# Spectrum products with real and imaginary parts on the partitions, one turning fewer, and the input loaded a second time

### Which function is being tuned?

```python
xn = _layernorm(x)
x = x + _L0_attn_ref(xn, ...) + _L0_ffn_ref(xn, ...)      # x is L0_attn_u, (2, 2048, 128)
# in _L0_attn_ref, after a projection and a depthwise convolution of three taps:
h = _hyena_filter(L, D, w1, b1, w2, b2, filt_bias, filt_decay)
n_fft = 2 * L
for n in range(ORDER):
    v_fft = jnp.fft.rfft(v, n=n_fft, axis=-1)
    h_fft = jnp.fft.rfft(h[n], n=n_fft, axis=-1)
    y = jnp.fft.irfft(v_fft * h_fft, n=n_fft, axis=-1)[..., :L]
    v = y * x[:, n]
return v.transpose(0, 2, 1) @ w_out.T + b_out
...
xn = _layernorm(x)
x = x + _L1_attn_ref(xn, ...) + _L1_ffn_ref(xn, ...)
```

### What does the change do?

- The 16-point table `TURNF` is now the stationary operand: one matmul of 512 columns for each group in place of four of 128. Real parts land on partitions 0 to 63, imaginary ones on 64 to 127.
- A step's product is then three VectorE operations: one 128x512 with the real parts of the filter (`HRE`, on both halves of the partitions), and two 64x512 with its imaginary parts (`HIM`, negated on the upper half) whose output lies on the other half of the partitions. GpSimd joins with one 128x512 addition, in place of two of 128x256.
- `turn_y` and ScalarE's copy behind it are gone: the sum is the stationary operand of `rows_back` as it is.
- The filter's spectrum is kept differently: ScalarE copies the real half, a DMA on ScalarE's queue (four of 512 KB) copies it to the other 64 partitions (`ld_half`), and VectorE writes the imaginary half twice, as it is and negated.
- `HIM` takes the place of `X`. So `X` is loaded a second time, 4 x 512 KB, on SyncE's queue, behind the zero fill and the stores; GpSimd adds the bias to it at q = 16, the first step of convolution 1.
- The zero fill waits until all of `ld_half` has landed.
- The router's second turning moves from the middle of `spread(1, ...)` to the filter's first group, with a bank of its own.

```diff
--- before.py
+++ after.py
@@ -195,7 +195,8 @@
 
 
         BATCHES = [view(rG + T * D * n, B, NI, D) for n in range(3)]
-        H = view(rH, 2, NGR, 4 * NI)
+        HALF_P = P // 2
+        HRE = view(rH, NJ, CH)
 
         Z, ZGROUP = view(rA, NGR, 2, NI, 4), view(rA, NGR, P)
 
@@ -205,10 +206,8 @@
         MI = view(rI, NI, 2, P)
 
         ZT = view(rY, 2, CH)
-        T1 = view(rY + 1024, 2, GPB, 2, 4 * NI)
-        T2 = view(rY + 2048, 2, GPB, 2, 4 * NI)
-        YS, YGROUP = view(rY + 3072, 2, GPB, 2, 4 * NI), view(rY + 3072, 2, GPB, P)
-        YT = view(rF + 4096, CH), view(rH + 8192, CH)
+        T1 = view(rY + 1024, 3, CH)
+        T2 = view(rY + 2560, 2, CH)
 
         WRES = view(rH + 4096, 3 * OD + E0)
         rB = rH + 4096 + 3 * (OD + E0)
@@ -243,6 +242,9 @@
         W1S = view(small + 4 * D, FH, parts=EMB)
         W2S = view(small + 4 * D + FH, 2 * D, parts=FH + 1)
         WOUT = view(small + 6 * D + FH, D)
+        HIM = [view(at, CH) for at in (*range(rX, rX + 8 * CH, CH), rY + 7 * CH, small, rH + 16 * CH, rF + 8 * CH,
+                                       *range(s0, s0 + 4 * CH, CH))]
+        assert len(HIM) == NJ and T * D == 8 * CH and s0 + 4 * CH <= rI + 6528 and 2 * 2 * D == CH
 
         SCO, COR, RNK, WGT3 = (view(s0 + 8 * P + NI * 8 * n, NI, 8) for n in range(4))
         WGT = view(s0 + 8 * P + NI * 24, NI * 8)
@@ -407,6 +409,8 @@
         h_dec = sem("h_dec")
         h_ready = [sem("h_ready_even"), sem("h_ready_odd")]
         spec_in = sem("spec_in")
+        spec_re = sem("spec_re")
+        ld_half = sem("ld_half")
 
         s1_mm = sem("s1_mm")
         s1_in = sem("s1_in")
@@ -415,8 +419,6 @@
         d_mm = sem("d_mm")
         prod_in = sem("prod_in")
         y_in = sem("y_in")
-        ti_mm = sem("ti_mm")
-        ti_in = sem("ti_in")
         di_mm = sem("di_mm")
         w_in = sem("w_in")
         s3_mm = sem("s3_mm")
@@ -630,6 +632,7 @@
             sp.wait_ge(res_out, T)
             sp.dma_start(MI, dft_i).then_inc(ld_dft, 16)
             sp.wait_ge(fill_set, 4)
+            sp.wait_ge(ld_half, 16 * (NJ // 4))
             to = xrows.rearrange("(p n r) d -> p n r d", p=P, n=ZPARTS)
             for n in range(ZPARTS):
                 sp.dma_start(to[:, n], ZERO.unsqueeze(1).broadcast_to((P, XROWS // P // ZPARTS, RW)))\
@@ -640,6 +643,9 @@
                   .then_inc(st_wexp, 16)
             sp.wait_ge(st_wexp, 32)
 
+            sp.wait_ge(prod_in, NJ)
+            for n in range(4):
+                sp.dma_start(X[:, 8 * n:8 * n + 8, :], x[:, 8 * n:8 * n + 8, :]).then_inc(ld_x[n], 16)
             sp.wait_ge(gated, NI // 2)
             for dst, src in ((UP1, w_up), (WAT, w_at)):
                 sp.dma_start(dst, src).then_inc(ld_w1, 16)
@@ -769,25 +775,18 @@
                 pool.wait_ge(h_dec, j + 1)
                 filter_bias(nc.gpsimd, j).then_inc(h_ready[0], 1)
 
-            pool.wait_ge(s1_mm, NI)
-            pool.wait_ge(ln_xn[0], normed_by(0, NCH))
-            pool.wait_ge(ln_xn[1], normed_by(1, NCH))
-            for n in range(NCH):
-                ins = nc.gpsimd.tensor_tensor(out=X[:, TPC * n:TPC * (n + 1), :], in0=X[:, TPC * n:TPC * (n + 1), :],
-                                              in1=BOUT.unsqueeze(1).broadcast_to((P, TPC, D)), op=ALU.add)
-            ins.then_inc(bout_in, 1)
-
             for q in range(2 * NJ):
                 if q == NJ:
+                    for n in range(NCH):
+                        pool.wait_ge(ld_x[n // 2], 32)
+                        xs = X[:, TPC * n:TPC * (n + 1), :]
+                        ins = nc.gpsimd.tensor_tensor(out=xs, in0=xs, in1=BOUT.unsqueeze(1).broadcast_to((P, TPC, D)),
+                                                      op=ALU.add)
+                    ins.then_inc(bout_in, 1)
                     pool.wait_ge(gated, NI // 2)
                     nc.gpsimd.memset(WB1[:, :, :], 0.0).then_inc(pool_set, 1)
                 pool.wait_ge(prod_in, q + 1)
-                if q >= 2:
-                    pool.wait_ge(ti_mm, q - 1)
-                s = q % 2
-                nc.gpsimd.tensor_tensor(out=YS[:, s, :, 0, :], in0=T1[:, s, :, 0, :], in1=T2[:, s, :, 1, :],
-                                        op=ALU.subtract)
-                nc.gpsimd.tensor_tensor(out=YS[:, s, :, 1, :], in0=T1[:, s, :, 1, :], in1=T2[:, s, :, 0, :],
+                nc.gpsimd.tensor_tensor(out=T1[:, q % 3, :], in0=T1[:, q % 3, :], in1=T2[:, q % 2, :],
                                         op=ALU.add).then_inc(y_in, 1)
 
             for n, (whole, hi, lo) in enumerate(((GW0, GWH0, GWL0), (UW0, UWH0, UWL0))):
@@ -950,12 +949,18 @@
                     act.wait_ge(d_mm, J - 1)
                 nc.scalar.activation(ZT[:, J % 2, :], PS[J % 2], ACT.Copy).then_inc(t_in, 1)
 
-            def turned_y(q):
-
-                act.wait_ge(ti_mm, q + 1)
-                if q >= 2:
-                    act.wait_ge(di_mm, q - 1)
-                nc.scalar.activation(YT[q % 2], PS[4 + q % 2], ACT.Copy).then_inc(ti_in, 1)
+            def filter_re(j):
+
+                act.wait_ge(d_mm, j + 1)
+                if j == 0:
+                    act.wait_ge(rt_w, 2)
+                nc.scalar.activation(HRE[0:HALF_P, j, :], PS[2 + j % 2][0:HALF_P, :], ACT.Copy).then_inc(spec_re, 1)
+
+            def filter_half(n):
+
+                act.wait_ge(spec_re, 4 * (n + 1))
+                act.dma_start(HRE[HALF_P:P, 4 * n:4 * (n + 1), :], HRE[0:HALF_P, 4 * n:4 * (n + 1), :])\
+                   .then_inc(ld_half, 16)
 
             def back_rows(q):
 
@@ -967,18 +972,22 @@
             router0_exp(1)
             for i in range(NI):
                 spread_copy(i)
+            turned_z(0)
             for j in range(NJ):
-                turned_z(j)
+                if j + 1 < NJ:
+                    turned_z(j + 1)
+                if j and j % 4 == 0:
+                    filter_half(j // 4 - 1)
+                filter_re(j)
+            filter_half(NJ // 4 - 1)
             for c in range(2):
                 for i in range(NI):
                     spread_copy(NI * (c + 1) + i)
-                for step in range(NJ + 4):
+                for step in range(NJ + 3):
                     if step < NJ:
                         turned_z(NJ * (c + 1) + step)
-                    if 0 <= step - 3 < NJ:
-                        turned_y(NJ * c + step - 3)
-                    if 0 <= step - 4:
-                        back_rows(NJ * c + step - 4)
+                    if 0 <= step - 3:
+                        back_rows(NJ * c + step - 3)
 
             for n, (whole, hi) in enumerate(((GW0, GWH0), (UW0, UWH0))):
                 if n == 0:
@@ -1267,7 +1276,7 @@
                     normalise(wgt, cor, red, red2, 1e-20, NI).then_inc(rt_w, 1)
                 if step == 8:
                     dve.wait_ge(rt_tr, n + 1)
-                    nc.vector.tensor_copy(WTT[:, n, :], PS[0][:, 0:P]).then_inc(rt_out, 1)
+                    nc.vector.tensor_copy(WTT[:, n, :], PS[(0, 6)[n]][:, 0:P]).then_inc(rt_out, 1)
 
 
             for t in range(T):
@@ -1332,9 +1341,12 @@
                 router0(1, step)
             for j in range(NJ):
                 dve.wait_ge(d_mm, j + 1)
-                nc.vector.tensor_copy(H[:, :, GPB * j:GPB * (j + 1), :].rearrange("p r g c -> p g r c"),
-                                      bank(2 + j % 2, GPB, 2, 4 * NI)).then_inc(spec_in, 1)
-            router0(1, 8)
+                im = PS[2 + j % 2][HALF_P:P, :]
+                nc.vector.tensor_copy(HIM[j][0:HALF_P, :], im)
+                nc.vector.tensor_scalar(out=HIM[j][HALF_P:P, :], in0=im, scalar1=-1.0, scalar2=None, op0=ALU.mult)\
+                  .then_inc(spec_in, 1)
+                if j == 1:
+                    router0(1, 8)
 
             def residual(j):
 
@@ -1362,17 +1374,20 @@
             def spectrum_products(q):
 
                 c, j = divmod(q, NJ)
+                at = NJ // 2 * c + j % (NJ // 2)
                 dve.wait_ge(d_mm, NJ + q + 1)
                 if q == 0:
                     dve.wait_ge(spec_in, NJ)
+                    dve.wait_ge(ld_half, 16 * (NJ // 4))
                 if q >= 2:
                     dve.wait_ge(y_in, q - 1)
-                xs = bank(2 + q % 2, GPB, 2, 4 * NI)
-                first = NGR // 2 * c + GPB * j % (NGR // 2)
-                for part, dst in ((0, T1), (1, T2)):
-                    h = H[:, part, first:first + GPB, :].unsqueeze(2).broadcast_to((P, GPB, 2, 4 * NI))
-                    ins = nc.vector.tensor_tensor(out=dst[:, q % 2], in0=xs, in1=h, op=ALU.mult)
-                ins.then_inc(prod_in, 1)
+                if q >= 3:
+                    dve.wait_ge(di_mm, q - 2)
+                zs, top, low = PS[2 + q % 2], slice(0, HALF_P), slice(HALF_P, P)
+                nc.vector.tensor_tensor(out=T1[:, q % 3, :], in0=zs, in1=HRE[:, at, :], op=ALU.mult)
+                nc.vector.tensor_tensor(out=T2[top, q % 2, :], in0=zs[low, :], in1=HIM[at][low, :], op=ALU.mult)
```

(42 more changed lines are left out.)

### Where does the old version spend its time?

The page is one execution under the profiler, slowest core; times in us unless marked ns, Lnnn a source line. Parts: engine busy times, 40 slices in busy tenths (PEclk is TensorE's granted clock), DMA queues, the critical chain, the costliest instruction groups (busy, mean ns, idle before and its releaser), DMA issues.

```text
span 631.8 us, 11489 instructions
## 1 busy us (share of the span) xinstructions
PE 573.0 (91%) x3698; PEld 508.0 (80%) x3698; DVE 408.1 (65%) x1090; ACT 308.1 (49%) x567; POOL 300.4 (48%) x296
## 2 busy tenths in 40 slices
PE   5899999999999999999999898998898898999850
PEld 2879988989988899878888787787677677888740
DVE  6858996415421444334454788799877888676776
ACT  4470335456643566144366655746765733554310
POOL 5620036016510455246433358748547777777450
PEclk9999999999999999999999999999999999999985
DMA  7350099999999750233322223311412322333517
GB/s 224 128 231 36 2 211 144 145 141 136 142 142 145 154 192 1 67 77 88 97 81 62 62 78 95 95 34 40 139 36 76 89 69 69 102 88 90 176 40 264
DMA packets 80321, 67.71 MB, mean 107 GB/s; under 512 B 6965, under 2 KB 73078, under 8 KB 79463
## 3 DMA queue, kind: packets, MB, share of 16 engines
q1 hardware_dynamic: 75798, 57.85, 45.0%
q0 software_dynamic: 4320, 8.92, 4.2%
q10 hardware_dynamic: 146, 0.21, 0.1%
HBM read 34.05 MB, written 32.91 MB: 106 GB/s over the span
## 4 chain that ended last, share of the span: by engine, by line
PE 57%; issue 14%; DVE 11%; POOL 10%; ACT 4%; DMA 3%; POOLq 0%; SPq 0%; ACTq 0%; DVEq 0%
PE banks L1691 7%; PE banks L1693 7%; PE banks L1692 7%; PE banks L1802 6%; PE banks L1821 4%; PE banks L1909 3%; PE banks L2062 3%; PE banks L1791 3%; POOL expert_rows L818 3%; POOL arena L848 3%; PE banks L1777 2%; PE banks L1776 2%; PE banks L1812 2%; PE banks L2047 2%; DMA arena<-result_rows 1%
## 5 line engine op out<-in xcount | busy, mean ns | idle before, releaser
L833 POOL DMA_INDIRECT result_rows<-arena x71 | 68.5, 965 | 30.1 <-issue 18.3
L818 POOL DMA_INDIRECT expert_rows<-arena x64 | 63.3, 988 | 26.5 <-issue 17.5
L848 POOL TENSOR_TENSOR arena<-arena 128x512 f32<-128x512 f32 x32 | 42.5, 1327 | 67.3 <-DVE arena L1525 67.2
L1374 DVE TENSOR_TENSOR arena<-banks,arena 128x512 f32<-128x512 f32 x64 | 41.2, 686 | 49.8 <-PE banks L1802 49.2
L1525 DVE TENSOR_TENSOR arena<-banks,arena 128x512 f32<-128x512 f32 x48 | 33.0, 688 | 48.2 <-PE banks L1693 36.3
L1909 PEld LDWEIGHTS banks<-arena 128*128 128x128 f32 x384 | 48.7, 191 | 8.9 <-POOL arena L848 6.3
L788 POOL TENSOR_TENSOR arena<-arena 128x256 f32<-128x256 f32 x32 | 23.3, 727 | 68.0 <-DVE arena L1374 67.8
L1909 PE MATMUL banks<-arena 128*128 128x128 f32 x384 | 51.4, 277 | 3.9 <-POOL arena L848 3.8
L1802 PE MATMUL banks<-arena 128*128 128x128 f32 x384 | 50.9, 276 | 0.8 <-ACT arena L951 0.8
L1802 PEld LDWEIGHTS banks<-arena 128*128 128x128 f32 x384 | 46.6, 192 | 1.5 <-ACT arena L951 1.5
L1100 ACT ACTIVATE arena<-banks 128x512 f32<-128x512 f32 x48 | 28.7, 598 | 38.4 <-PE banks L1693 32.4
(11 more groups left out here) (278 smaller groups left out, 1653.6 us busy)
## 6 DMA issues: line engine op xcount, KB each, us to landing
expert_rows<-arena SPq DMA_DIRECT2D x12, 1430.0 KB, 31.0
arena<-expert_weights SPq DMA_DIRECT2D x64, 128.0 KB, 3.4
arena<-expert_rows SPq DMA_DIRECT2D x71, 65.0 KB, 1.9
arena<-result_rows SPq DMA_DIRECT2D x8, 512.0 KB, 5.9
arena<-in_x SPq DMA_DIRECT2D x4, 512.0 KB, 6.6
arena<-in_dft_f SPq DMA_DIRECT2D x1, 2048.0 KB, 9.4
normed_hi<-xnt_hi SPq DMA_DIRECT2D x1, 2048.0 KB, 6.6
normed_lo<-xnt_lo SPq DMA_DIRECT2D x1, 2048.0 KB, 11.1
```

The source lines that it names most:

```text
L818: pool.indirect_dma_start(out=xrows, out_offset=bass.IndirectOffsetOnAxis(ap=SLOT[:, k, t:t + 1], axis=0), in_=XNF[:, t, :], in_offset=Non ...
L833: pool.indirect_dma_start(out=yrows, out_offset=bass.IndirectOffsetOnAxis(ap=DEST[:, i, n:n + 1], axis=0), in_=YB[:, i % YBUFS, n, :], in_ ...
L848: nc.gpsimd.tensor_tensor(out=AM0[slot % 2], in0=AM0[slot % 2], in1=WB0[:, m, :], op=ALU.mult).then_inc(weighted, 1)
L1374: ins = nc.vector.tensor_tensor(out=dst[:, q % 2], in0=xs, in1=h, op=ALU.mult)
```

### How long did it take before?

| what | value |
|---|---|
| median of 3 runs | 633.33 us (633.19 to 634.04) |
| profiled execution | 633.59 us, span 631.8 us |
| granted TensorE clock, mean | 0.985 |
| busy PE / DVE / ACT / POOL | 573.0 / 408.1 / 308.1 / 300.4 us |
| filter spectrum (`turn_z`, `spectrum`, J below 16) | 99.9 to 121.8 us, 1.33 us a group |
| convolution 0, steps to last `rows_back` | 137 to 181 us |
| convolution 1, steps to last `rows_back` | last group's matmuls start up to 254.0 us |
| VectorE, one 128x512 product from PSUM | 686 ns (two a step) |
| DMA engines busy, 95 to 205 us | 90% or more in each slice, 139 to 154 GB/s in most |

### What was expected?

The prediction took SyncE's queue to bound the kernel: convolution 1's last addition comes 50 us later, less 1 us for the shorter tail, so 633.3 + 49 = 682 us, with a range of 672 to 694 us.

### What happened to the run time?

New time over old: 1.0885, so slower.

The changed kernel takes 690.55 us (median of 10 runs, 688.27 to 694.09) where the kernel before took 634.38 us (10 runs). The ratio is 1.0885, with a 95% interval of 1.0852 to 1.0917: slower by 56 us. The profiled execution took 688.69 us, its span is 686.9 us (before 631.8 us).

A forecast was written before the change was run, and what follows sets the result against it.

The forecast's parts named there:

- The place of the load decides: On SyncE's queue the input is loaded again only after fill and stores end near 254 us, landing at 264 us.
- Where the wait begins: GpSimd waits for the input from q = 16, near 200 us; VectorE and TensorE stop for over 60 us.
- The fill's own length: On SyncE's queue, without the table's load beside it, the fill with its stores needs some 127 us.
- Convolution 1 after the stall: First addition near 268 us; sixteen steps put the last near 301 us, where it was at 251 us.
- What follows keeps its length: The stages after convolution 1 take as long as before; the weights land inside its steps.
- The gain of the shorter steps: A convolution step falls from 2.66 to about 2.2 us, so 32 steps give back about 14 us.

### Why was the prediction right?

**The main cause.** The change loads the input a second time, on SyncE's queue, behind a zero fill of 17 MB and two stores, and holds this fill back until a copy of the filter's spectrum has landed. GpSimd's program adds the bias to this input before the first addition of convolution 1, and everything waits behind GpSimd: it stood for 82.2 us, TensorE for 58.7 us. The first product of the next stage came 55.7 us later than before, and the time rose by 56 us (634.4 to 690.6 us). With the second load moved to ScalarE's queue alone, the kernel took 644.7 us, with the fill started early alone 643.4 us, with both 628.6 us, 1.0% less than the kernel before. The fill ran some 10% faster in these three than in the changed kernel's own profile, and some 9 us of each difference from 690.6 us can come from that (an estimate: fill and stores took 125.6 us in the changed kernel, and 116.2 us in a later run of the kernel before with its fill held back).

**The place of the load decides: right.** The prediction took the input to be issued only when the fill and the stores were through, near 254 us; it was issued at 254.9 us. Moved to ScalarE's queue, it was issued at 178 us in the middle of the same fill, and its four loads took 13 us each, side by side. SyncE was held up twice: it spent 108.9 us issuing the fill's twelve transfers, and its program then waits until the two stores have landed. The Trainium skill, "DMA: Bandwidth & Descriptors", section on queues, rings and completion order, says that a ring is consumed in order, and that an engine goes round-robin between the queues that have work. The second half agrees with the trace: beside the fill a load of 512 KB took 13.1 us where it took 5.7 us behind it. The first half is not tested here, since the load was not in the ring while the fill ran. The same page's rules say that spreading transfers over several issuing engines does not help bandwidth. This agrees with the trace: with the input beside them, fill and stores took 121.3 us, where the held-back fill of the kernel before, with no such load beside it, took 116.2 us. The move took 46 us off because it went past a backlog.

**Where the wait begins: missed, at no cost.** GpSimd was forecast to meet its wait near 200 us and the others to stand for over 60 us. It met it at 177.1 us, right behind the last addition of convolution 0; TensorE had other work until 213.4 us and stood for 58.7 us. The end of the wait set the time, not its start.

**The fill's own length: right.** 127 us were forecast for fill and stores, worked out from the 135 us of before less the table's load; 125.6 us were measured (129.3 to 254.9 us). Luck has a part in it: in that later run of the kernel before they took 116.2 us. The fill started at 129.3 us and not at 127 us: VectorE's two operations in a filter group cost 1.43 us each time from start to start, not the 1.38 us of their summed durations (0.8 us for 16 groups), this execution reached the stage 0.5 us later, and the router's copy, put between two groups, took 0.3 us. The rest of the 2.3 us is not traced.

**Convolution 1 after the stall: a few us short.** The last addition was forecast near 301 us and came at 304.5 us. Its first one came 2.8 us later than forecast: the eight bias additions took 9.8 us, one after the other, from the landing of the first of the four loads on. Then the clock, which the sum left out, cost 1.9 us: TensorE had been idle, the granted clock was 0.50 (the lower level, 1.2 GHz), and one step from addition to addition took 4.04 us where the later ones took 2.19 us. The second addition gave 0.9 us of that back, since its products were ready and it followed after 1.3 us. The windows of the changed kernel (us; busy us and instructions of each engine; granted clock; DMA share; GB/s):

```profile
230.00:272.00 42.00, 0.00 (x0) 0.00 (x0) 0.00 (x0) 0.00 (x0) 12.72 (x11) 0.50 0.88 157
272.00:276.00 4.00, 3.90 (x15) 3.28 (x16) 2.07 (x3) 1.20 (x2) 2.55 (x3) 0.58 0.38 100
276.00:290.00 14.00, 14.00 (x94) 11.13 (x93) 13.10 (x19) 6.51 (x12) 7.10 (x6) 1.00 0.59 202
290.00:304.00 14.00, 13.12 (x84) 10.05 (x83) 13.32 (x20) 6.62 (x12) 8.22 (x7) 1.00 0.00 0
304.00:313.00 9.00, 7.35 (x27) 5.97 (x27) 1.15 (x2) 2.66 (x4) 4.84 (x3) 0.62 0.01 2
```

**What follows keeps its length: missed by 3 us.** At the end of convolution 1 the clock fell a second time, to 0.62 in the last window; in the kernel before, and in the one with both edits, it stayed at 1.00 through this stage. The gather behind it took 16.0 us (308.4 to 324.4) where it took 13.7 us before (255.0 to 268.7), and the step ahead of it 0.7 us more. Prediction and measurement differ by 8.5 us: 3.5 us until the last addition, 3 us here, and the remaining 2 us are what the profiled execution (688.7 us) lies below the median (690.6 us).

**The gain of the shorter steps: twice what was measured.** The prediction counted 14 us for 32 steps, at 2.66 less 2.2 us, and put the time without the stall at about 620 us. With neither the input nor the weights behind the fill (the load on ScalarE's queue and the fill started early) the kernel takes 628.6 us, 7 us less than the 635.8 us of the kernel before beside it. The step that failed is that 32 shorter steps give back 32 times the difference; the forecast of 682 us did not rest on it. A step fell even further, to 2.13 to 2.19 us, but VectorE sets it now: three products of 0.69 us, one behind the other, the two on 64 partitions as long as the one on 128.

```profile
152.11 0.69 DVE L1387 TENSOR_TENSOR arena<-banks,arena 128x512 f32<-128x512 f32 x1
152.82 0.69 DVE L1388 TENSOR_TENSOR arena<-banks,arena 64x512 f32<-64x512 f32 x1
153.53 0.68 DVE L1389 TENSOR_TENSOR arena<-banks,arena 64x512 f32<-64x512 f32 x1
154.24 0.69 DVE L1387 TENSOR_TENSOR arena<-banks,arena 128x512 f32<-128x512 f32 x1
```

Before, TensorE set the pace and worked through the ends of a convolution as well: 16 steps at 2.66 us are 42.6 us of its 44.9 us. Now 16 steps at 2.13 us are 34.1 us of 40.0 us, and 5.9 us are the way in and the way out, in which VectorE has no product to work on. That is 4.9 us a convolution. In the filter's stage VectorE sets the pace too (1.43 us a group, where it was 1.33 us), and that stage with the one behind it takes 1.8 us more. The Trainium skill, "VectorE: DVE Perf Modes", section on why a reduction cannot go along the partitions, says that VectorE streams along the free dimension with one lane for each partition; the 0.69 us for both 64 and 128 partitions agree with it.

### What carries over to other kernels?

A transfer in a queue costs what stands ahead of it: before an early-needed load is appended, read from the timeline of the queue when it comes free, and put the load on another queue or the bulk transfer behind it. Slack counts for what needs it: in the kernel before, the fill could start 43 us later at no cost that could be measured, with 7 us to spare; once the input stood behind it, starting the fill 48 us earlier took 47 us off (some 9 us of which may be the faster fill). Not tried here were the bias additions moved behind convolution 1, or the load put ahead of the two stores, which hold the queue for 16.6 us. When a change moves the bound of a pipelined stage to another engine, count the whole stage from first to last event, since the ends grow while the step shrinks.

### What did the runs show of the hardware?

- The rate during the same zero fill was 141 GB/s in the profile of the kernel before and 144 GB/s in that of the changed one, and 156 to 161 GB/s in the four kernels run later: the changed one with the input on ScalarE's queue, with the fill started early and with both, and the kernel before with its fill held (160 GB/s). The same kernel before had the lower rate in one set of runs and, with its fill held, the higher one in the other; what sets the rate stays open.
- The granted clock fell not only in the stall. In the changed kernel it was 1.00 from 276 to 304 us, with TensorE busy 94 to 100%, and 0.62 from 304 to 313 us, at the end of convolution 1. With the fill started early it did the same: 1.00 from 228 to 258 us, 0.57 from 258 to 266 us. The kernel before has 1.00 through this stage and passes the same waits of 0.69 us at full clock; both kernels with the second fall had come out of a stall of TensorE (58.7 and 10.8 us). What sets it off stays open. The Trainium skill, "TensorE: Matmul & The Clock Gate", section on the HAM clock gate, has the low level follow on idleness; the first fall agrees (0.50 after the stall), the second came after steady work.
